# The centring of both norms in the first expert layer, moved from GpSimd to VectorE

## The diff under test

Five centrings, `pre` of groups 2 and 3 and `post` of groups 0, 1 and 2, are now done by VectorE in `experts_dve`, at e=1 and e=3, each in four instructions that subtract the mean and multiply. GpSimd keeps the addition of the small constant, the power and the skip addition; the negation of the mean falls away for these five. The power of `post` now stands ahead of the skip addition on GpSimd. The centring of the last group, half on GpSimd, stays, and its negation counts from zero.

```diff
-        def norm_centre_dve(dve, ch, i, g, tiles=GROUP):
-            held(dve, (ch.rstd_done, i + 1), (ch.turned, i))
+        def norm_centre_dve(dve, ch, i, g, *ready, tiles=GROUP):
+            held(dve, (ch.rstd_done, i + 1), (ch.turned, i), *ready)
...
-        PRE_AT = {"stats": 0, "turn": 2, "hi": 2, "lo": 2, "gates": 3, "rows": 7}
+        PRE_AT = {"stats": 0, "centre": 1, "turn": 2, "hi": 2, "lo": 2, "gates": 3, "rows": 7}
...
-        POST_AT = {"stats": 1, "turn": 4, "hi": 4, "lo": 4, "a": 5, "b": 6, "wh": 7}
-        POST_AT_LAST = {"stats": 1, "turn": 4, "hi": 4, "lo": 4, "b": 5, "wh": 6}
+        POST_AT = {"stats": 1, "centre": 3, "turn": 4, "hi": 4, "lo": 4, "a": 5, "b": 6, "wh": 7}
+        POST_AT_LAST = {"stats": 1, "centre": 3, "turn": 4, "hi": 4, "lo": 4, "b": 5, "wh": 6}
...
                 if g > 0 and e == OUT_AT + 1:
                     out_dve(dve, g - 1)
+                if 0 < g < LAST and e == PRE_AT["centre"]:
+                    norm_centre_dve(dve, pre, g + 1, g + 1, (skip_added, g + 1))
+                if g > 0 and e == post_at(g)["centre"]:
+                    norm_centre_dve(dve, post, GROUPS + g - 1, g - 1)
...
         def last_centre_gp(gp):
-            held(gp, (post.rstd_done, LAST_POST + 1), (post.negated, GROUPS), (post.turned, LAST_POST))
+            held(gp, (post.rstd_done, LAST_POST + 1), (post.negated, 1), (post.turned, LAST_POST))
...
             for g in range(GROUPS):
                 if 0 < g < LAST:
-                    norm_neg_gp(gp, pre, g + 1, g + 1)
                     norm_rstd(gp, pre, g + 1)
-                    norm_centre_gp(gp, pre, g + 1, g + 1, g + 1)
+                if g > 0:
+                    norm_rstd(gp, post, GROUPS + g - 1)
+                if 0 < g < LAST:
                     skip_gp(gp, g + 1, g + 1)
-                if g > 0:
-                    norm_neg_gp(gp, post, GROUPS + g - 1, g - 1)
-                    norm_rstd(gp, post, GROUPS + g - 1)
-                    norm_centre_gp(gp, post, GROUPS + g - 1, g - 1, g - 1)
                 if g < LAST:
                     gate_exp_gp(gp, g + 1)
             last_rstd_gp(gp)
-            norm_neg_gp(gp, post, GROUPS + LAST, LAST)
+            norm_neg_gp(gp, post, GROUPS + LAST, 0)
```

## The program it belongs to

```python
def _layernorm(x, axis=-1, eps=1e-05):
    m = jnp.mean(x, axis=axis, keepdims=True)
    v = jnp.var(x, axis=axis, keepdims=True)
    return (x - m) / jnp.sqrt(v + eps)
...
x = x + gnn0(_layernorm(x))        # attention of the first layer
x = x + ffn0(_layernorm(x))        # first experts; ffn0 returns tokens + gated experts
x = x + gnn1(_layernorm(x))        # second graph layer
x = x + ffn1(_layernorm(x))        # second experts
```

## Baseline

| | |
|---|---|
| time, median of 3 runs | 265.58 us (265.21 to 265.7) |
| the profiled execution's own time | 265.42 us |
| its span, slowest core | 263.5 us (cores from 261.7) |
| granted TensorE clock, slowest core | 0.987 |
| busy over the span | PE 231.8, DVE 195.3, ACT 154.8, POOL 124.5 us |
| busy in 171 to 190 us (group 1 and the start of group 2) | PE 16.91, DVE 12.97, ACT 9.14, POOL 8.59 of 19.00 us |
| busy in 190 to 209 us (group 2 and the start of group 3) | PE 17.93, DVE 11.96, ACT 9.65, POOL 7.22 of 19.00 us |

### Profiler output for the unedited kernel

The page is one execution under the profiler, slowest core; times in us unless marked ns, Lnnn a source line. Parts: engine busy times, 40 slices in busy tenths (PEclk is TensorE's granted clock), DMA queues, the critical chain, the costliest instruction groups (busy, mean ns, idle before and its releaser), DMA issues. The chain is left out here.

```text
span 263.5 us, 4794 instructions; the slowest of 8 cores (261.7 to 263.5 us)
## 1 busy us (share of the span) xinstructions
PE 231.8 (88%) x1544; PEld 158.0 (60%) x1544; DVE 195.3 (74%) x614; ACT 154.8 (59%) x267; POOL 124.5 (47%) x168
## 2 busy tenths in 40 slices
PE   1689889999999998999989979779989978993995
PEld 0545547777777766777767534334545433982795
DVE  1949999888989999998867268886576575666533
ACT  1354776667676785757677755626536437761341
POOL 2799999766566898562011501681480060301100
PEclk9999999999999999999999999999999999999599
DMA  6984777474445414940000000000000000000000
GB/s 166 253 249 160 223 208 189 131 238 162 160 159 159 162 40 154 288 160 1 2 0 2 1 0 0 2 0 0 1 4 0 1 0 2 1 2 0 0 2 20
DMA packets 6798, 21.78 MB, mean 83 GB/s; under 512 B 1491, under 2 KB 4214, under 8 KB 4470
## 3 DMA queue, kind: packets, MB, share of 16 engines
q1 hardware_dynamic: 6624, 21.28, 26.4%
q10 hardware_dynamic: 150, 0.20, 0.4%
HBM read 21.35 MB, written 0.13 MB: 81 GB/s over the span
## 5 line engine op out<-in xcount | busy, mean ns | idle before, releaser
L449 POOL TENSOR_SCALAR mask_slot<-slotA 128x256 bf16<-128x256 int32 x56 | 65.3, 1166 | 22.2 <-DVE mx L497 19.1
L538 ACT ACTIVATE pT<-bank 128x512 f16<-128x512 f32 x64 | 38.0, 598 | 30.2 <-PE bank L520 30.0
L560 PE MATMUL bank<-pT,v 128*128 128x256 f16 x384 | 51.4, 273 | 0.0
L533 DVE TENSOR_TENSOR pT<-bank,pT 128x512 f16<-128x512 f32 x64 | 42.9, 685 | 9.0 <-ACT pT L538 8.1
L474 PE MATMUL bank<-xT,tT 128*128 128x512 f16 x192 | 45.7, 387 | 0.0
L520 PE MATMUL bank<-ident,z 128*128 128x128 f32 x256 | 38.4, 274 | 4.5 <-DVE pT L533 3.6
L560 PEld LDWEIGHTS bank<-pT,v 128*128 128x128 f16 x384 | 37.5, 98 | 3.8
L520 PEld LDWEIGHTS bank<-ident,z 128*128 128x128 f32 x256 | 29.7, 141 | 10.4 <-issue 5.6
L497 DVE CUSTOM_DVE_ANT_0 z<-bank,mask_slot 128x512 f32<-128x512 f32 x56 | 35.2, 683 | 0.6
L831 PE MATMUL bank<-hid_ring,w2a 128*128 128x512 f32 x64 | 33.4, 602 | 1.6 <-DVE hid_ring L820 1.4
L509 ACT ACTIVATE z<-z,neg_max 128x2048 f32<-128x2048 f32 x16 | 31.9, 1996 | 1.8 <-DVE neg_max L501 1.8
(11 more groups left out here) (217 smaller groups left out, 370.2 us busy)
## 6 DMA issues: line engine op xcount, KB each, us to landing
slotA<-in_adj SPq DMA_DIRECT2D x16, 1024.0 KB, 6.3
x<-in_x SPq DMA_DIRECT2D x4, 256.0 KB, 5.6
w1b_raw<-in_w1b SPq DMA_DIRECT2D x1, 1024.0 KB, 10.5
w2b<-in_w2b SPq DMA_DIRECT2D x1, 1024.0 KB, 13.8
raw<-in_w1a SPq DMA_DIRECT2D x1, 512.0 KB, 8.2
w2a<-in_w2a SPq DMA_DIRECT2D x1, 512.0 KB, 7.3
raw<-in_wqkv ACTq DMA_DIRECT2D x1, 192.0 KB, 4.7
out<-x SPq DMA_DIRECT2D x1, 128.0 KB, 1.9
```

The source lines that it names most:

```text
L449: return eng.tensor_scalar(mask_of(n)[:, cols], adj_slot[:, n % ADJ_RING, cols], 0.0, MASKED, ALU.is_le, ALU.mult)
L533: eng.tensor_tensor(pT16[:, u // 2, keys, 1, rows], src, pT16[:, u // 2, keys, 0, rows], ALU.subtract).then_inc(A.s[f"spilled{q % 2}"], 1)
L538: eng.activation(pT16[:, u // 2, keys, 0, rows], src, ACT.Copy).then_inc(A.s["spilled_hi"], 1)
L560: mm = pe.matmul(bank[6 + w][:, 0:PAIR * P], v16[:, j, s, :], pT16[:, w, j, t, :], start=j == 0 and n == 0, stop=j == TILES - 1 and n == 2)
```

## On the chip

The edit cost 1.5% of the run time.

The changed kernel took 269.49 us (median of 4 runs, 269.40 to 269.81), the kernel before 265.64 us beside it: a ratio of 1.0151, 95% interval 1.0133 to 1.0168. The change makes the kernel slower by 3.85 us; 266.5 us with a range of 265.0 to 267.8 had been forecast.

The account below looks back on a forecast made before the run. TensorE was taken to set the pace, fed by VectorE's in-order multiplications. Losses of 1.1 and 0.7 us less a gain of 0.85 gave about 0.95 us more, so 266.5 us, range 265.0 to 267.8.

Parts of the forecast that it names:

- The waits on GpSimd go, and TensorE then waits for VectorE: Ahead of the norms' transposes: 5.5 us of TensorE waits for GpSimd's centring vanish; TensorE waits for VectorE's multiplications instead.
- Four centrings cost VectorE 1.05 us: In VectorE's in-order queue: four centrings add about 1.05 us, so groups 1 and 2 get 2.1 us each.
- Group 1 loses 1.1, group 2 0.7, group 3 gains 0.85 us: First experts: multiplications about 1.1 and 0.7 us later in groups 1 and 2; group 3's mix about 0.85 us sooner.
- Group 1 has no slack because of the weight splits: Group 1 by e=5: VectorE has 0.79 and 0.16 us idle beside the second layer's weight splits; hardly any slack.
- The way to the other side, 264.7 us: Sooner transposes remove VectorE waits; groups 1 and 2 cost nothing, group 3's gain stays; faster by over 0.2%: chance 0.17.

## Afterwards

### Why the forecast had the side right and the size wrong

266.5 us was forecast, 265.0 to 267.8, and 269.49 us was measured beside 265.64 for the kernel before. The main cause is VectorE's queue in the first experts, and what it did to TensorE's clock. Of the loss of 3.85 us about 1.7 us is delay on VectorE's path, about 2 us is TensorE at half clock after the stops that this made in group 1, and 0.6 us lies outside the span. These are rounded and measured by different runs, so they sum to a little more than the loss.

- **The waits on GpSimd go, and TensorE then waits for VectorE.** Right. 5.5 us of waits for GpSimd's centring vanished; waits for the multiplied hidden layer and the post norm's remainder took their place: 7.4 us on the slowest core, against 1.4 us ahead of mixes in the kernel before.
- **Four centrings cost VectorE 1.05 us.** Right only where GpSimd is still: 1.11 us. The change also put the skip addition behind the power of `post`, so that it ran when VectorE centred `post`. One centring then took 1.08 us in place of 0.34, four took 1.85. With the skip addition alone back in its old place every one took 0.34 us, and groups 1 and 2 each became about 0.75 us shorter. The forecast has no term for the new order on GpSimd, and so did not ask what would run beside VectorE.
- **Group 1 loses 1.1, group 2 0.7, group 3 gains 0.85 us.** Measured, on cores whose clock stayed: 1.46, 1.14 and a gain of 0.88. The sum was to be 0.95 us and is 1.72. The collisions of centring and skip addition are 1.5 us of it: with the skip addition put back the three groups took 59.31 us against 59.11 before the change. So the terms that the forecast did count came out at 0.2 us and not at 0.95. That its sum lies as near as it does to the measured 1.72 is luck: the queue was counted too high and the collision not at all, and most of the 3.85 us comes from what was not counted.
- **Group 1 has no slack because of the weight splits.** VectorE's two splits of the second layer's first weight, 1.2 us each, stand there. Right: with them moved to where VectorE waited, group 1 with the same centrings was 0.82 us shorter than before the change. What moving them brings without the change was not run; in the kernel before, GpSimd's four `pre` centrings beside such a split took 2.69 us in group 1, and 1.74 without one in group 2.
- **No term for TensorE's clock.** This is the step that failed worst: the forecast took every TensorE duration as fixed, so its sum had only delays in it. After three stops of 1.38, 1.43 and 1.26 us in group 1 the granted clock fell to half (from 1.00 to 0.50) on four of eight cores of the profiled execution, and group 1 took 24.03 to 25.67 us there and 22.7 on the others. The time is that of the slowest core, so a few such cores are enough. With idle matrix products in these stops, and VectorE's delay unchanged, the clock stayed on all cores and the loss fell from 1.51 to 0.66%. An execution of the changed kernel in which no core lost its clock took 267.69 us, the others 269.4 to 270.0. A forecast without the clock should have come out near that execution; 266.5 us lies 1.2 below it, by the 0.77 us of the groups and the time outside the span.
- **Nothing outside the span.** The forecast counted only the path of the engines. Execution time less the slowest span rose from about 1.85 to 2.45 us, with or without the other costs. With group 1's centrings back on GpSimd it was 1.88 us. The forecast has no term for this either, and its cause is not shown.
- **The way to the other side, 264.7 us.** The forecast's strongest rival was that VectorE would lose so many of its own waits that the queue cost nothing. Transposes that come sooner did shorten VectorE's wait for ScalarE's copy, from 6.0 to 2.4 us in the first experts, 3.6 us less, but the five centrings put 7.0 us into its queue (three of 1.11 and two of 1.85), and its waits for the gate power and for the spread gates stayed (2.3 us, and 8.0 to 8.1 on a core with its clock up).

What stays open: why the same stops halved the clock on some cores and not on others, which of the three stops it takes, and what the 0.6 us outside the span is.

### What to carry to other kernels

Before work moves to the engine that feeds the bottleneck, list that engine's queue in the very stretch and look for other work that could stand elsewhere: here the weight splits filled group 1, and with them moved it gained 0.82 us in place of losing 1.46. Ask, too, whether moving such work would help the old kernel as well. When the order on the relieved engine changes, check what will now run beside what, since VectorE and GpSimd can block each other: here one centring took 1.08 us in place of 0.34. And when a change gives TensorE more stops close together, look at the granted clock of every core, not only at the sum of the waits.

### What the runs showed of the hardware

- On four of eight cores the granted clock fell from 1.00 to 0.50 at three stops of TensorE within ten us, of 1.38, 1.43 and 1.27 us: within the third on two cores, about 0.6 us behind it on two. With the skip addition back in its old place the stops were 1.38, 0.72 and 1.25 us, and it fell on three of eight. In the kernel before, stops of 1.44 and 1.67 us with work between them left it at 1.00 on all cores. The same program with the same stops kept the clock on some cores and lost it on others, and in one execution out of five lost it on none.
- A VectorE `tensor_scalar` in f32 that started 0.27 us behind a GpSimd `tensor_tensor` took 1.08 us in place of 0.34. The same GpSimd `tensor_tensor`, started 0.16 us behind a VectorE `scalar_tensor_tensor` of 1.22 us, took 2.18 us in place of 1.27.
- Time outside the span was about 1.85 us for the two programs whose queue 14 loaded 11 instruction packets and about 2.45 us for all those with 10, whatever the rest did, but for two of 29 executions of the kernel before (2.34 and 2.46 us). The page of the changed kernel has

```profile
q14 instruction: 10, 0.08, 0.1%
```

and the page of the kernel with group 1 on GpSimd

```profile
q14 instruction: 11, 0.09, 0.1%
```

This goes together in seven programs, two against five; that one causes the other was not tried.
